# A three-slot ring for GpSimd's scaled outputs, started one slot further, with the small GpSimd operations between two pairs of scalings

## What was changed

The ring gets a third slot (`more`, a tile of its own). GpSimd scales batch 2 ahead of its loop, and in the loop's step j two chunks of batch j + 3, then the negative means of batch j and the factors of batch j - 1, then the other two chunks of batch j + 3. `affine(p)` now waits for `turn(p - 3)`. TensorE's `turn` is written out for all 16 batches in place of a loop over pairs, and the scratch space of the dynamic DMA is set to 8192 bytes.

```diff
+        more = sb("more", [P, SLOT])
+        def ring_slot(p):
+            return (RING0, RING0 + 1, MORE)[p % 3]
...
-            def affine(p):
-                q, j = p % 2, order[p]
-                pool.wait_ge(turned, C * (p - 1))
-                for c in range(C):
-                    nc.gpsimd.tensor_scalar(slot(RING0 + q, c), slot(OUT0 + j, c), coef(0, c, j), coef(1, c, j),
+            def affine(p, chunks=range(C)):
+                j = order[p]
+                if p >= 3:
+                    pool.wait_ge(turned, C * (p - 2))
+                for c in chunks:
+                    nc.gpsimd.tensor_scalar(slot(ring_slot(p), c), slot(OUT0 + j, c), coef(0, c, j), coef(1, c, j),
                                             ALU.mult, ALU.add).then_inc(aff_p, 1)
...
+            affine(2)
             for j in range(B):
-                if j + 2 < B:
-                    affine(j + 2)
+                if j + 3 < B:
+                    affine(j + 3, range(2))
                 negative_means(j)
                 if j:
                     over_deviations(j - 1)
+                if j + 3 < B:
+                    affine(j + 3, range(2, C))
...
-            turn(0, 0, first=True)
-            turn(0, 1, first=True)
-            with pe.Fori(1, B // 2) as pair:
-                for q in range(2):
-                    turn(pair, q)
+            for p in range(B):
+                turn(p)
...
-    nc = bacc.Bacc("TRN2", target_bir_lowering=False, num_devices=1)
+    nc = bacc.Bacc("TRN2", target_bir_lowering=False, num_devices=1, dynamic_dma_scratch_size=8192)
```

More of the change, by code:

```diff
@@ L34, in build @@
     SLOTS = T0 + 2
+    MORE = SLOTS
     BN_EPS = LN_EPS = 1e-5
@@ L65, in build @@
         whi_last, wlo_last = split_part("whi_last", 2), split_part("wlo_last", 3)
+        more = sb("more", [P, SLOT])
         def slot(s, c=None, n=1):
+            if isinstance(s, int) and s == MORE:
+                return more[:, :] if c is None else more[:, c * N:(c + n) * N]
             if c is None:
@@ L956, in _, with turn @@
                 mm.then_inc(o_full, 1)
-            def turn(pair, q, first=False):
-                j = pair * 2 + q
-                if first:
+            def turn(p):
+                q = p % 2
+                if p < 2:
                     pe.wait_ge(aff_v, q + 1)
@@ L964, in turn @@
                 else:
-                    pe.wait_ge(aff_p, C * (j - 1))
+                    pe.wait_ge(aff_p, C * (p - 1))
                 for n in range(C):
-                    if not first:
-                        pe.wait_ge(summed, C * (j - 2) + n + 1)
+                    if p >= 2:
+                        pe.wait_ge(summed, C * (p - 2) + n + 1)
                     for k in range(C):
                         mm = nc.tensor.transpose(bank[C * q + n][:, k * P:(k + 1) * P],
-                                                 arena[:, (RING0 + q) * SLOT + k * N + n * P:][:, 0:P], ident[:, :])
+                                                 slot(ring_slot(p), k)[:, n * P:(n + 1) * P], ident[:, :])
                     mm.then_inc(turned, 1)
```

## What the kernel has to compute

```python
scores = x.mean(axis=1) @ router_w + router_b
top1 = jnp.argmax(scores, axis=-1)
support = jnp.einsum('bnh,bhk->bnk', x, expert_w[top1])
out = jnp.einsum('bnm,bmk->bnk', adj, support)
# mean and var of out per expert (over its batches and all rows), m and inv = rsqrt(var + eps) per batch
y = (out - m) * inv * bn_gamma[top1][:, None, :] + bn_beta[top1][:, None, :]
return _layernorm(x + jax.nn.relu(y), axis=-1)
```

## The kernel as it stood

| what | value |
|---|---|
| median of three runs | 442.25 us |
| the profiled execution | 441.84 us, its span 439.5 us |
| busy share of the span | TensorE 91%, VectorE 82%, ScalarE 54%, GpSimd 29% |
| busy in 400 to 405 us | VectorE 5.00, ScalarE 4.54, GpSimd 5.00, TensorE 2.94 of 5.00 us |
| DMA in 400 to 405 us | share 1.01, 423 GB/s |
| first and last scaling of GpSimd start at | 369.1 and 422.8 us |

### One profiled run, no edit

One profiled execution on the slowest core, in us unless ns is written; L12 is line 12 of the kernel. 1 busy time (PEld: TensorE's weight loads), 2 busy tenths in 40 slices (PEclk: granted clock), 3 DMA queues, 4 the chain that ended last, 5 costly groups with the idle time before them and its releaser, 6 DMA issues.

```text
span 439.5 us, 6749 instructions
## 1 busy us (share of the span) xinstructions
PE 400.7 (91%) x1906; PEld 335.4 (76%) x1906; DVE 358.8 (82%) x841; ACT 238.7 (54%) x485; POOL 127.6 (29%) x164
## 2 busy tenths in 40 slices
PE   8999999999999999999999999999999998546550
PEld 8887888888888888888888888888888887445540
DVE  3788698787878787878787878787878979999996
ACT  5536254545454545454545454545454327899995
POOL 0040434040404040404040404040400015999960
PEclk9999999999999999999999999999999999988975
DMA  7920743525252525252525252525252519999998
GB/s 295 373 100 1 268 160 149 191 96 191 95 191 95 191 95 191 95 191 95 191 95 191 95 191 95 191 95 191 95 191 95 210 77 368 328 415 424 425 421 296
DMA packets 13388, 85.09 MB, mean 194 GB/s; under 512 B 1728, under 2 KB 1728, under 8 KB 3520
## 3 DMA queue, kind: packets, MB, share of 16 engines
q1 hardware_dynamic: 11072, 68.18, 40.5%
q0 software_dynamic: 2304, 16.78, 10.5%
HBM read 68.18 MB, written 16.78 MB: 193 GB/s over the span
## 4 chain that ended last, share of the span: by engine, by line
PE 80%; DVE 13%; issue 2%; DMA 1%; ACT 1%; POOL 1%; POOLq 0%; DVEq 0%; SPq 0%
PE bank L839 27%; PE bank L840 26%; PE bank L841 26%; DVE arena L802 6%; DVE arena L817 5%; DMA arena<-adj_t_dram 1%; PE bank L970 1%; DVE alo L518 1%; POOL arena L323 0%; PE bank L846 0%; DVE xlo L518 0%; ACT router_rows L486 0%; DVE row_stats L810 0%; DVE arena L725 0%; ACT arena L462 0%
## 5 line engine op out<-in xcount | busy, mean ns | idle before, releaser
L839 PE MATMUL bank<-ahi,xhi 128*128 128x512 f32 x256 | 101.2, 395 | 0.7 <-DVE alo L518 0.7
L840 PE MATMUL bank<-alo,xhi 128*128 128x512 f32 x256 | 99.8, 390 | 0.0
L841 PE MATMUL bank<-ahi,xlo 128*128 128x512 f32 x256 | 99.6, 389 | 0.0
L839 PE MATMUL bank<-thi,whi 128*128 128x512 f32 x240 | 93.5, 389 | 0.0
L840 PE MATMUL bank<-tlo,whi 128*128 128x512 f32 x240 | 93.4, 389 | 0.0
L841 PE MATMUL bank<-thi,wlo 128*128 128x512 f32 x240 | 93.4, 389 | 0.0
L267 POOL DMA_DIRECT2D arena<-w_dram x16 | 9.2, 578 | 264.6 <-issue 264.6
L389 ACT ACTIVATE thi<-bank 128x512 fp32r<-128x512 f32 x64 | 37.7, 597 | 78.9 <-PE bank L841 78.4
L518 DVE TENSOR_TENSOR xlo<-arena,xhi 128x512 fp32r<-128x512 f32 x64 | 42.4, 718 | 27.7 <-ACT xhi L358 22.5
L378 ACT ACTIVATE whi<-arena 128x512 fp32r<-128x512 f32 x60 | 32.9, 620 | 56.5 <-DMA arena<-w_dram 56.5
L557 DVE TENSOR_TENSOR tlo<-bank,thi 128x512 fp32r<-128x512 f32 x64 | 43.5, 687 | 24.0 <-ACT thi L389 23.8
(11 more groups left out here) (102 smaller groups left out, 541.1 us busy)
## 6 DMA issues: line engine op xcount, KB each, us to landing
arena<-x_dram SPq DMA_DIRECT2D x32, 1024.0 KB, 4.9
arena<-w_dram POOLq DMA_DIRECT2D x16, 1024.0 KB, 5.1
arena<-adj_t_dram SPq DMA_DIRECT2D x15, 1024.0 KB, 4.8
out_dram<-arena SPq DMA_DIRECT2D x13, 1024.0 KB, 8.5
out_dram<-arena SPq DMA_DIRECT2D x12, 256.0 KB, 3.2
router_rows<-router_dram SPq DMA_DIRECT2D x1, 1026.0 KB, 11.8
arena<-adj_t_dram SPq DMA_DIRECT2D x2, 512.0 KB, 6.9
gamma_beta<-gamma_beta_dram SPq DMA_DIRECT2D x1, 16.0 KB, 8.7
```

The costliest lines, as they stand in the source:

```text
L839: nc.tensor.matmul(dst, shi, mhi, start=start, stop=False)
L840: nc.tensor.matmul(dst, shi, mlo, start=False, stop=False)
L841: return nc.tensor.matmul(dst, slo, mhi, start=False, stop=stop)
```

## Expected

The prediction took the last stage to be bound by VectorE working without a gap, with GpSimd nearly full. It summed 442.25 + 0.7 (start) - 0.5 (end) to about 442.4 us, range 440.4 to 444.0 us.

## On the chip

The kernel needs nearly the same time, 0.20% more.

The change takes 443.16 us (median of 15 runs, 442.62 to 443.93); the kernel before, in the same comparison, 442.11 us (15 runs, 441.61 to 442.97). The ratio is 1.0020, 95% interval 1.0013 to 1.0026: slower by 0.9 us, clear of noise.

A forecast was written before the change was run, and what follows sets the result against it.

The forecast's parts named there:

- a deeper ring has nearly no wait to remove: Last stage: VectorE works without a gap; GpSimd's scaling waited for a ring slot once, 1.0 us, at the start.
- the two engines holding each other up: VectorE's layer-norm writes beside GpSimd's scalings in SBUF: three take 1.99 us, against 1.45 us between scalings.
- the start: Start of the last stage: slot wait goes (1.0 us less), two more scalings add 1.7 us; about 0.7 us later.
- the late first write: Start of the last stage: VectorE's first layer-norm write comes about 0.7 us later, behind two more GpSimd scalings.
- the transposes written out and the scratch: TensorE's unrolled transposes and the smaller scratch: counted as nothing.
- the end of the stage: GpSimd finishes scalings two chunks sooner, so one or two sets of writes lose less: 0.3 to 0.5 us back.
- within 0.2%: Whole kernel: the outcome of a time within 0.2%, given chance 0.41.
- the steps between start and end: Steady state of the last stage: same cyclic order of GpSimd's work and same waits, so nothing moves.
- way to slower: Last stage: worse VectorE-GpSimd phase, 13 sets each lose 0.1 us beside the late start, 444.2 us; slower: chance 0.30.
- Small operations in the middle of a batch's scalings: Rival B of the experiments, GpSimd's last-stage loop: this order is worse in every step; no chance given.

## Afterwards

### Why the time rose

**The main cause.** At the head of the last stage GpSimd is behind VectorE, and a layer-norm write of VectorE that meets a scaling of GpSimd under way is held up. The change puts two further scalings (1.52 us) ahead of the first means that GpSimd owes VectorE, and gains 0.93 us by starting without the slot wait. Net, GpSimd is 0.57 us later at the second means (376.33 for 375.76 us), and the kernel is 0.9 us slower (443.16 us for 442.11, ratio 1.0020). With the new order alone, without the early start, the kernel was 1.6 us slower (ratio 1.0036); with the early start and the old order, 0.75 us faster (0.9983). The two add up to the 0.9 us of the change. In the two traces the head of the stage holds 0.52 us of the delay of 0.91 us with which VectorE's last set starts; where the other 0.4 us comes from isn't shown (see the rivals).

**What the prediction had right.** It said that VectorE works without a gap, so a deeper ring has nearly no wait to remove but the one of 1.0 us at the start; the changed trace has that wait gone, and the ring with the old order gained 0.75 us. It read the long sets of writes as the two engines holding each other up, which the narrower scalings confirm. It priced the start at 1.7 us of scalings less 1.0 us of wait, 0.7 us net. By the end of the first set of writes the changed kernel was 0.56 us behind (375.72 us for 375.16): the size is about right, but only half of it was the late first write that it named (0.27 us), the other half was a longer set (2.82 us for 2.53). It counted the transposes written out and the scratch as nothing: alone they gave a ratio of 0.9996 (0.9987 to 1.0005). The time lies inside the range of 440.4 to 444.0 us, which is 3.6 us wide; against the kernel before, the forecast was 0.2 us slower and 0.9 us was measured, so the range holds the result by its width more than by the sum.

**The step that failed.** The prediction let the end of the stage give 0.3 to 0.5 us back, as GpSimd is through its scalings two chunks sooner, and so came to about 442.4 us and held "within 0.2%" the likeliest. The measured 443.16 us, against 442.11 us of the kernel before in the same comparison, has no such refund. GpSimd's last scalings did end half a microsecond sooner (423.06 us for 423.57). But the last four sets together took 6.03 us for 6.05 before: one of them fell from 1.70 to 1.45 us, and the one ahead of it rose from 1.45 to 1.68 us. The last twelve sets together took 19.68 us, not less than the 19.26 of before. The four other kernels with full-width scalings took 19.71 and 19.81 us with the old order, 19.71 and 20.16 us with the new one. The sum also put the steps between start and end at nothing, and there the changed kernel lost about 0.4 us. The prediction named such a loss only as its way to slower, 0.1 us more in each of 13 sets; a third of that was measured.

**What was told too simply.** The prediction put all of the start's cost down to a late first write. With the first means moved ahead of the two scalings, VectorE's first write started on time (372.67 us) and the kernel was as slow as with the change (443.82 us against 442.87, ratio 1.0019). The loss went into the second and third sets, of 2.88 and 2.45 us. At the start the cost follows GpSimd's backlog, and a backlog isn't removed by moving the one result that is waited for.

**That the two engines hold each other up is shown, not argued.** With each scaling cut to a quarter of its columns, all fifteen sets took 1.46 to 1.48 us, 22.0 us in sum for 25.95. It goes the other way too: four scalings took 3.02 us with no layer-norm write beside them and up to 3.52 us with one. The Trainium skill, page "SBUF — State Buffer", section "SBUF: two separate sides", says that a VectorE operation in a two-port mode and a GpSimd operation share one port pair as an exclusive lock, held for a whole instruction. The trace agrees as far as it goes: three writes take 1.45 us alone, and up to 2.88 us beside scalings of 0.76 us each. Which mode the writes ran in, no run here shows.

**Rivals.** Small operations in the middle of a batch's scalings could cost in each step. The last twelve sets took 19.26 to 19.81 us in three kernels with the old order and 19.68 to 20.16 us in three with the new one, which overlap, and at quarter width the sums of all sets are 22.01 us (old) and 22.07 us (new); a cost of a few tenths of a us in all is not excluded. A profile is one execution, and where a set meets a scaling shifts from one to another: the same old order with two slots gave 6.69 us for the first three sets in one kernel (a profiled execution of 441.84 us) and 7.10 us in the one with the transposes written out (442.56 us), though over all runs their times don't differ. So the 0.42 us by which the last twelve sets of the changed kernel exceed those of before are not put down to the order. They fit how early GpSimd catches up: while it was behind, the steps took 3.95 us each, and after its first wait for VectorE's sums 8.43 us for two; that wait came at 406.97 us before and at 399.56 us in the changed kernel. No run varied this by itself. TensorE's granted clock differed between the two traces as well (from 405 to 410 us 1.00 of full speed before, 2.4 GHz, and 0.50 in the changed kernel, 1.2 GHz), but in both VectorE waited for the transposes just once, for 0.3 us. The 0.2 us behind VectorE's last write stay unexplained.

### What to carry to other kernels

A deeper ring pays for the waits that it removes and no more: look for the slot wait in the list of waits first (here one, 1.0 us). When an engine is to be "one step further", ask what it owes others at that moment; if it is already behind, the work put ahead delays all that follows it until it has caught up. Here the deeper ring with the old order was worth 0.75 us (of which the written-out transposes and the scratch may be 0.2 us, ratio 0.9996 alone, not clear of noise), and the reordering cost 1.6 us, with two slots as with three.

### What the runs showed of the hardware

- A set of three 128x512 float32 VectorE writes from SBUF to SBUF took 1.44 to 1.48 us where no 128x512 scaling of GpSimd was running at its start, and 1.51 to 2.88 us where one was, clustered near 1.52, 1.68, 2.0, 2.14, 2.45 and 2.85 us and not spread evenly. GpSimd was held up as well: its 128x4 operations took 0.20 us alone and up to 0.50 us during a set. VectorE's residual sums, which read PSUM beside SBUF, took 0.68 us in the median beside full-width scalings and 0.69 us beside quarter-width ones.
- A GpSimd scaling of 128x512 took 0.76 us alone (3.02 us for four) and one of 128x128 0.43 us (1.73 us for four): a quarter of the columns took 57% of the time.
- With VectorE's last write 4.3 us sooner (quarter-width scalings, old order) the span was only 1.6 us shorter. The DMA engines were full from 400 to 435 us (share 1.01 to 1.04, 392 to 431 GB/s), so at a span of about 438 us the loads and stores set the end.
